# Two stage loads moved behind the first rows, warm-up matmuls recounted, layer 1's gate scores made one step sooner

**Profile.** How to read it: one execution, slowest core, us unless ns; L and a number is a source line. 1 busy time by engine, 2 the same in 40 slices (tenths; PEclk the granted TensorE clock), 3 DMA queues, 4 the chain that set the end, 5 groups by cost and what they waited for, 6 DMA issues and landing times.

```text
span 293.3 us, 8462 instructions
## 1 busy us (share of the span) xinstructions
PE 262.4 (89%) x2212; PEld 228.2 (78%) x2212; DVE 216.4 (74%) x1067; ACT 188.2 (64%) x598; POOL 181.8 (62%) x208
## 2 busy tenths in 40 slices
PE   7899999889999999999897987875899999999990
PEld 7576666556999999999885564552699999999980
DVE  4699998996987888887763996798676456665550
ACT  2778888544797778788418886752465555555640
POOL 7166888777777545455624368775377776555452
PEclk9999999999999999999999999999799999999997
DMA  7998101676679889883155001158468689898500
GB/s 200 341 398 354 39 30 34 188 265 169 207 227 280 256 253 266 268 251 115 33 145 166 3 20 50 42 153 303 131 169 260 180 283 287 240 275 273 179 24 0
DMA packets 39965, 53.97 MB, mean 184 GB/s; under 512 B 5707, under 2 KB 26321, under 8 KB 39664
## 3 DMA queue, kind: packets, MB, share of 16 engines
q1 hardware_dynamic: 35088, 43.94, 50.2%
q0 software_dynamic: 4544, 9.09, 8.6%
q10 hardware_dynamic: 288, 0.40, 0.5%
HBM read 43.00 MB, written 11.36 MB: 185 GB/s over the span
## 4 chain that ended last, share of the span: by engine, by line
PE 53%; DVE 20%; issue 8%; POOL 8%; DMA 4%; SPq 2%; ACT 2%; POOLq 1%; DVEq 0%; ACTq 0%
PE bank L1263 20%; PE pO L1274 20%; POOL sorted_rows L383 4%; DVE ROW L814 4%; POOL ROW L372 3%; DVE bnB L700 3%; PE bank L1251 3%; PE bank L1188 2%; PE bank L1080 2%; DMA X<-in_x_dram 2%; PE pO L1134 1%; DMA rows<-sorted_rows 1%; PE pO L1080 1%; DVE ROW L703 1%; ACT xn L489 1%
## 5 line engine op out<-in xcount | busy, mean ns | idle before, releaser
L566 ACT ACTIVATE hT<-bank,stage 128x128 f32<-128x128 f32 x312 | 88.4, 366 | 31.6 <-PE bank L1263 30.5
L1263 PE MATMUL bank<-rT,stage 128*128 128x128 f32 x624 | 84.1, 279 | 0.4 <-DVE rT L967 0.4
L1274 PE MATMUL pO<-W,hT 128*128 x624 | 81.9, 275 | 0.0
L1263 PEld LDWEIGHTS bank<-rT,stage 128*128 128x128 f32 x624 | 77.1, 194 | 1.0 <-DVE rT L967 0.8
L383 POOL DMA_INDIRECT sorted_rows<-ROW,slot x64 | 63.4, 990 | 22.7 <-issue 17.5
L1274 PEld LDWEIGHTS pO<-W,hT 128*128 128x128 f32 x624 | 75.7, 192 | 0.0
L421 POOL DMA_INDIRECT x_rows<-ob,rows x39 | 38.0, 975 | 27.5 <-DVE ob L995 20.1
L421 POOL DMA_INDIRECT out_dram<-ob,rows x39 | 38.0, 974 | 24.8 <-DVE ob L986 18.9
L951 DVE TENSOR_SCALAR hat<-rows 128x128 f32<-128x128 f32 x78 | 27.8, 356 | 14.7 <-DMA rows<-sorted_rows 13.4
L372 POOL TENSOR_TENSOR ROW<-pinB,minus_half 128x8 f32<-128x8 f32 (+2 forms) x14 | 20.9, 1491 | 14.6 <-DVE pinB L746 14.4
L489 ACT ACTIVATE xn<-X,nmA,rA 128x128 f32<-128x128 f32 x60 | 24.8, 482 | 7.7 <-DVE nmA L683 7.6
(11 more groups left out here) (182 smaller groups left out, 404.0 us busy)
## 6 DMA issues: line engine op xcount, KB each, us to landing
stage<-in_EX_dram SPq DMA_DIRECT2D x78, 323.0 KB
rows<-sorted_rows SPq DMA_DIRECT2D x78, 72.0 KB, 3.2
W<-in_W_dram SPq DMA_DIRECT2D x2, 2048.0 KB, 13.8
X<-x_rows SPq DMA_DIRECT2D x8, 276.0 KB, 5.4
X<-in_x_dram SPq DMA_DIRECT2D x8, 256.0 KB, 6.2
ctxT<-in_ctxT_dram SPq DMA_DIRECT2D x8, 256.0 KB, 6.4
sorted_rows<-pad_rows SPq DMA_DIRECT2D x18, 72.0 KB, 14.5
sorted_rows<-ROW,slot POOLq DMA_INDIRECT x64, 2.6
```

The lines of the kernel that those rows point to most:

```text
L566: ins = act.activation(hT[s % 3][:, part], pH[s % 3][:, part], func, bias=stage[s % NS][:, F + c:F + c + 1])
L1263: ins = pe.matmul(pH[s % 3][:, part], stage[s % NS][:, part], rT[s % 3][:, :], start=True, stop=True)
L1274: ins = pe.matmul(pO[:, s % 2, 0:D], hT[s % 3][:, c * P:(c + 1) * P], W2[l][:, bass.ds(experts[l][s] * F + c * P, P)], start=c == 0, stop= ...
```

**Timings so far.**

- median of three runs: 298.18 us (296.58 to 304.65)
- the profiled execution: 295.23 us, span 293.3 us
- granted TensorE clock, mean: 0.988
- TensorE busy: 262.4 us (89%)
- VectorE, ScalarE, GpSimd busy: 216.4, 188.2, 181.8 us
- chain that ended last: TensorE 53%, VectorE 20%, issue 8%, GpSimd 8%, DMA 4%
- layer 1, 202 to 204 us, then 204 to 206 us: DMA share 1.00, then 0.07
- layer 1, 208 to 210 us, then 210 to 212 us: granted clock 0.50, then 0.68
- rows of layer 0 and of layer 1: first load issued: 65.10 us, 205.32 us

**Task.**

```python
x = x + tanh(g_xattn[0]) * xattn0(layernorm(x), ctx, ctx, ...)   # softmax(q k^T) v per sequence of 64
x = x + tanh(g_ffn[0])   * ffn0(layernorm(x), ...)
#   expert = argmax(x @ centroids.T); out = x + sigmoid(x.centroid) * (relu(xn @ w1[e].T + b1) @ w2[e].T + b2)
x = x + tanh(g_xattn[1]) * xattn1(layernorm(x), ctx, ctx, ...)
x = x + tanh(g_ffn[1])   * ffn1(layernorm(x), ...)
#   gates = softmax(logits); expert = argmax(gates); score = max(gates)
#   out = score * (gelu(x @ w1[e] + b1[e]) @ w2[e] + b2[e])
```

**Patch.** Six stages instead of eight are loaded ahead of the rows; the other two follow the second and the fourth load of rows. In front of the last batch's ranks layer 1 runs three warm-up products (each of 512 columns, in two matmul passes) instead of one, and behind them both layers run two (before: four in layer 0, one in layer 1). The gate scores of a batch of layer 1 (sum, reciprocal, scaling) move on VectorE from the next step's `route_pick` into the same step's `residual`. GpSimd's scatters of layer 1 are dealt out anew: in step 2, four before `pow_b` instead of two behind it; in step 3, two before it instead of two before and one behind; in step 6, eight instead of nine. Twenty in all, as before.

```diff
-    NS, NR, NO, NF = 8, 16, 8, 8
-    SCATTERS = (((2, 0),) + ((3, 0),) * 3 + ((9, 0), (0, 0)), ((0, 2), (2, 1), (3, 0), (3, 0), (9, 0), (0, 0)))
+    NS, NR, NO, NF = 8, 16, 8, 6
+    SCATTERS = (((2, 0),) + ((3, 0),) * 3 + ((9, 0), (0, 0)), ((4, 0), (2, 0), (3, 0), (3, 0), (8, 0), (0, 0)))
...
-            def route_pick(l, b, scored=None):
+            def route_pick(l, b):
...
-                if scored is not None:
-                    ss = slice(*BATCHES[scored])
-                    dve.wait_ge(s_cact, nb_(l, scored))
-                    sums = mark(dve.reduce_sum(gsum[:, ss], ge[:, ss, :], X_AXIS))
...
-                if scored is not None:
-                    after(sums)
-                    sums = mark(dve.reciprocal(grec[:, ss], gsum[:, ss]))
...
-                if scored is not None:
-                    after(sums)
-                    dve.tensor_scalar(ROW[:, ss, C4], grec[:, ss], tanh_g[:, 3:4], None, ALU.mult).then_inc(s_cols, 1)
...
-            def residual(l, i, table):
+            def residual(l, i, table, scored):
...
                 if i + 1 < G:
                     row_max(l, i + 1)
+                if scored is not None:
+                    ss = tiles_of(scored)
+                    dve.wait_ge(s_cact, nb_(l, scored))
+                    sums = mark(dve.reduce_sum(gsum[:, ss], ge[:, ss, :], X_AXIS))
...
                 row(2)
+                if scored is not None:
+                    after(sums)
+                    sums = mark(dve.reciprocal(grec[:, ss], gsum[:, ss]))
...
                 row(3).then_inc(s_x1, 1)
+                if scored is not None:
+                    after(sums)
+                    dve.tensor_scalar(ROW[:, ss, C4], grec[:, ss], tanh_g[:, 3:4], None, ALU.mult).then_inc(s_cols, 1)
...
-                        route_pick(l, b, b - 1 if l == 1 and 1 <= b <= LATE else None)
+                        route_pick(l, b)
...
-                    residual(l, i, b == EARLY)
+                    residual(l, i, b == EARLY, b if l == 1 and b is not None and b < LATE else None)
...
-                warm_up(1)
+                warm_up((1, 3)[l])
                 ranks(l, NB - 1)
-                warm_up((4, 1)[l])
+                warm_up(2)
```

**Estimate beforehand.** TensorE was taken as full outside the two ramps and layer 1's attention steps. Layer 0's 1.5 us less and layer 1's about 0.3 us more made 1.2 us less: from a median of 298.18 to 296.8 us, range 294.4 to 299.3.

**Effect.** The edit cost 1.4% of the run time.

The changed kernel takes 300.97 us, the median of four runs (300.18 to 301.06), against 297.38 us before: 1.0137 times as long, 95% interval 1.0075 to 1.0199. It is slower by about 4 us, and outside the predicted range. The profiled execution before, of 295.23 us, was quicker than all the timed ones of that kernel (295.45 us and more), so the two profiled executions, 5.8 us apart, make the loss look larger than it is.

The account below looks back on a forecast made before the run.

Parts of the forecast that it names:

- that the delay would be made good: Layer 1's attention: the pow comes 3 us late, the next two steps lose waits of 2.12 and 1.12, leaving 0.3–0.9 us.
- Layer 0's ramp: TensorE's passage from attention to experts: rows about 1.5 us sooner, two fillers end near 67.0, products start about 1.5 us sooner.
- Layer 1's ramp: More fillers keep TensorE's clock, saving about 1.2 us less added filler; most is given back waiting for late rows.
- The strongest way to the other side: Layer 1: the scatters' 3 us are not made good and reach the late rows too, giving 299.7 us.
- The chance of 0.92: Whole kernel: time within 2% of before; 0.04 each for faster or slower by over 2%.

**Why the prediction was wrong.**

**The main cause.** GpSimd works its queue off in program order, and in layer 1's attention step 2 (the first is step 0) the change puts four scatters in it ahead of an inverse square root, the pow, that VectorE waits for. With the whole change the kernel took 1.0137 times the time before (1.0075 to 1.0199); with the new order of scatters as the only change 1.0155 (1.0097 to 1.0213); with the whole change but the scatters in their old order 0.9965 (0.9927 to 1.0004) in twelve executions. Four earlier executions of that last kernel, on another chip, had given 1.0136 (1.0027 to 1.0245), and nothing here explains that; weighted by the executions counted, the two measurements average 1.000 (an estimate from them), still below the interval of the whole change. In the profile the pow's input was ready at 172.54 us and the pow began at 176.25, when the fourth scatter was out, and VectorE waited 3.89 us for it. From layer 1's first pow of a batch to the sixth batch's ranks it took 33.79 us with the whole change, 30.95 with the scatters in their old order and 30.43 before; to the last batch's ranks it took 43.70 us with the whole change, against 40.36 before.

The Trainium skill, PSUM — Partial Sum Buffer (Engine vs sequencer instructions), says that the queues of ScalarE, VectorE and GpSimd are strict first-in first-out; the trace agrees, with the 3.7 us by which the ready pow stood behind the scatters.

**The step that failed: that the delay would be made good.** The prediction saw the pow come about 3 us late, and then let the next two steps lose their own waits of 2.12 and 1.12 us, so that only 0.3 to 0.9 us would be left. The delay itself measured 3.96 us, since the scatters, which wait for their scores, began 4.4 us after the pow before and not 3.4; and 3.34 us of it were left at the end of attention. Where the prediction added up 1.5 us less in layer 0 and 0.3 us more in layer 1, the two profiles show 0.37 us more up to layer 1's first pow (from layer 0's last ranks) and 3.54 us more from there to the last product. Two things were missed in layer 1's attention:

- The waits it counted on did not go away. In the next step two scatters again stand ahead of the pow, and these wait for scores that VectorE makes only after the late pow: GpSimd was idle for 2.03 us, then scattered, and VectorE waited 1.35 us where it had waited 2.12; a step later it was 0.32 us where it had been 1.12. A queue that is late is late with its inputs too. Of the 3.24 us that were to come back, 1.57 did in these waits and 0.62 in the net; new waits of VectorE, of 0.33 us for slow scores and 0.16 us for exponentials, took part of the difference, and the rest is not itemised.
- The pause cost TensorE its clock. It had nothing to do for 3.33 us, and the granted clock was then 0.50 from 180 to 184 us: the eight products with the values took 2.17 us instead of 1.19. Most of this was hidden, since VectorE itself stood waiting for the next pow until 183.73 us; what it cost on VectorE's path is the wait of 0.33 us for the next scores.

**Layer 0's ramp, the passage of TensorE from attention to the experts, forecast 1.5 us sooner.** This was nearly right at its beginning and wrong in its worth. That two weight loads fewer ahead bring the rows about 1.5 us sooner held: the first load of rows was issued 3.83 us after the last of the twenty early scatters began, against 5.12 before (3.43 to 3.71 us in three other profiles with six stages ahead, 4.98 to 5.46 in three with eight). The first product began 3.33 us after the last batch's ranks, against 4.61 before; the third tile's was only 0.48 us sooner, since its rows now came behind a stage load. Nothing was left at the end of the layer: from its last ranks to the start of layer 1's value products it took 79.16 us, against 78.85. TensorE's lead was still 0.47 us at the 21st tile, gone at the 22nd, and a lag of 0.31 us from the 23rd on, behind a load of rows that took 5.49 us to land, where before none of the layer took over 4.2. The chain of waits of the kernel after shows that load, and the timeline VectorE's wait at its end:

```profile
103.57 5.49 DMA rows<-sorted_rows
```

```profile
109.08 0.35 DVE L951 TENSOR_SCALAR hat<-rows 128x128 f32<-128x128 f32 x1 [2.05 <-DMA rows<-sorted_rows]
```

The prediction took this stretch as full of TensorE and asked only about its beginning. The term of 1.5 us came to nothing in this profile; in three others with six stages and the new fillers the way from layer 0's last ranks to layer 1's first pow took 99.64, 99.76 and 100.35 us, against 100.00 before, so at most 0.4 us of it was kept.

**Layer 1's ramp, forecast to keep its clock and to give the gain back at the late rows.** This held. The first product's eight matmuls took 1.16 us at full clock instead of 1.80, the ramp (from the last ranks to the first tile's second product) was 1.81 us shorter, and from there to the last product it took 2.01 us longer, because the late rows, those of the last 26 tiles, came hardly sooner: the last of the 12 scatters that they wait for began 19.12 us after the last ranks, against 19.60. With six stages and the fillers as the only changes, the ramp gained 1.82 us, 1.51 were waited away, and the kernel took 1.0020 times the time before (0.9984 to 1.0057).

The Trainium skill, Perfetto Trace Analysis (DMA Instruction — SWDGE (GPSIMD)), says that the profile's interval of such a DMA ends when its descriptors are made, not when the data have moved. The trace agrees: the last scatter of layer 1 is shown as 0.97 us of GpSimd, and in the chain it stands for 3.44 us before the late rows are asked for.

**The moved scores** were given no price. Alone they cost 1.0063 (1.0030 to 1.0097): VectorE waits up to 0.24 us per step for exponentials that it used to find ready, attention was 0.52 us longer, and in the profile the ramp behind it ran at half clock for three tiles instead of two, which one profile does not show to be their doing. With six stages, the change's fillers and the old order of scatters beside them, no loss is left in the twelve executions (0.9965).

**The strongest way to the other side**, as the prediction had it, was that the 3 us are not made good and reach the late rows, with 299.7 us. In layer 1 that is what happened, but the prediction had put it outside its range and given it no chance of its own. Its 299.7 us still counted the 1.5 us of layer 0; the same sum without them gives 301.2 us, and 300.97 was measured. The chance of 0.92 for a time within 2% came true all the same, which says little for the mechanism.

Open: why the whole change with the old order of scatters took longer in its first four executions than in the twelve; how much of the loss by time (about 4 us) the 3.54 us between two single profiles stand for; and how often half-clock stretches fall in each kernel, of which each profile shows one execution. The new order of scatters was tested as a whole; that it is the four of step 2 that cost is read from the profile.

**What to carry to other kernels.**

Before work is put into an idle gap of an in-order queue, compare its length with the gap: here 4.9 us of scatters went into a gap of 2.75 us, ahead of an instruction on the path. Do not credit a delayed step with waits that it will lose later until you have asked what those later instructions wait for themselves. A gain at the start of a stage counts only if the last input of the stage comes sooner as well.

**What the runs showed of the hardware.**

One wait of 3.33 us on TensorE, at a granted clock of 1.00 from 170 to 176 us, was followed by a clock of 0.50. With the whole change but the old order of scatters the clock fell on fillers: four filler passes that take 1.98 us at full clock took 3.17, at a granted clock of 0.79 from 200 to 205 us, with the last steps of attention behind them. A wait of 1.98 us stood before it (granted clock 1.00 from 193 to 197.3 us); the same wait of 1.98 us with the whole change was not followed by a fall (1.00 from 198 to 206 us). Products that only keep the engine busy are themselves slowed when the clock falls.

The start of the program, with the same instructions, differed by up to 2.1 us between eight profiles (first scores at 11.53 us in one and at 13.63 us in another). Two profiles of such a kernel are better compared from a common event behind the start than by their spans.
